# A DLRM tower spread over the next tile's quarters, its top layers taken for two tiles at once

## The diff under test

The layers z1 and z2 are still made once per tile, in the next tile's second quarter, but after chunk 2 and no longer after chunk 0. top1, top2 and y are made only once for two tiles, on 256 columns: top1 (two PSUM banks of two blocks) after chunk 0 of the third quarter, top2 after chunk 0 and y after chunk 2 of the fourth. The Gram's third block moves from chunk 5 to chunk 6, and the turn of the hidden layer on VectorE from after the fourth product of a quarter to after the second. On ScalarE, all steps of the tower and the hold of the next factor now stand ahead of the copies of the Gram's first block. Context loads and stores of y are made for 256 batches at once. The numbering of the shared banks' uses (not shown) follows the new order.

```diff
 TOP1, TOP2, CTX = 512, 256, 16
 M1, M2 = TOP1 // 128, TOP2 // 128
 
+PAIR = 2
+WIDE = PAIR * TILE
+MBANK = BANK // WIDE
...
@@ -59,18 +63,27 @@
 
 SETS = 3
 LEAD = 1
-HIDDEN_TURN_AT = 3
-GRAM_AT = {3: (0, 1), 5: (2,)}
-TOP2_AT = 4
+HIDDEN_TURN_AT = 1
+
+TOWER_AT = {(1, 2): "z", (2, 0): "top1", (3, 0): "top2", (3, 2): "y"}
+GRAM_AT = {3: (0, 1), 6: (2,)}
 
 
 def product_rows(c):
     return min(ROWS[PRODUCTS[c][0]], ROWS[PRODUCTS[c][1]])
 
 
-def ends_tile(n):
-
-    return n // QUARTERS - 1 if n % QUARTERS == 1 and n > 1 else None
+def tower_step(n, c):
+
+    tile, q = divmod(n - QUARTERS, QUARTERS)
+    step = TOWER_AT.get((q, c))
+    if tile < 0 or step != "z" and tile % PAIR == 0:
+        return None, None
+    return step, tile
+
+
+def half_of_pair(r):
+    return slice(r % PAIR * TILE, (r % PAIR + 1) * TILE)
 
 
 def number_aux_uses():
...
         gram_x = sb("gram_x", [128, HALF_F, TILE])
         w_mirror = gram_h[0:ROWS[0], 0:4, :].rearrange("r a c -> r (a c)")[:, 0:CHUNKS * HID]\
             .rearrange("r (c k) -> r c k", k=HID)
-        z1_ctx = sb("z1_ctx", [HID + CTX, TILE])
+        z1_ctx = sb("z1_ctx", [HID + CTX, WIDE])
         z1_odd = sb("z1_odd", [HID, TILE])
-        z2 = sb("z2", [128, TILE])
-        top1 = sb("top1", [128, M1, TILE])
-        top2 = sb("top2", [128, M2, TILE])
-        y_sb = sb("y_sb", [1, TILE])
+        z2 = sb("z2", [128, WIDE])
+        top1 = sb("top1", [128, M1, WIDE])
+        top2 = sb("top2", [128, M2, WIDE])
+        y_sb = sb("y_sb", [1, WIDE])
 
         held_ps = [pb(f"held_ps{s}", [128, QCOLS]) for s in range(2)]
...
@@ -222,7 +229,7 @@
                         if t + 3 < TILES:
                             load_ids(t + 3)
                     load_arrays(t, q)
-            sp.wait_ge(y_stored, 16 * TILES)
+            sp.wait_ge(y_stored, 16 * TILES // PAIR)
 
         @block.gpsimd
         def _(pool):
...
 
             def sum_z1(r):
                 dve.wait_ge(aux_copied, AUX["z1", r])
-                nc.vector.tensor_tensor(z1_ctx[0:HID, :], z1_ctx[0:HID, :], z1_odd[:], ALU.add)\
-                  .then_inc(z1_summed, 1)
+                half = z1_ctx[0:HID, half_of_pair(r)]
+                nc.vector.tensor_tensor(half, half, z1_odd[:], ALU.add).then_inc(z1_summed, 1)
 
             nc.vector.memset(hx[0][:, :, HID + FIELDS:2 * HID], 0.0).then_inc(cleared, 1)
             nc.vector.memset(x_diag[:].rearrange("p l a g f -> p (l a g f)"), 0.0).then_inc(cleared, 1)
@@ -297,8 +304,8 @@
                             turn_hidden(turned)
                 else:
                     turn_hidden(turned)
-                if n >= LEAD and ends_tile(n - LEAD) is not None:
-                    sum_z1(ends_tile(n - LEAD))
+                if n - LEAD > QUARTERS and (n - LEAD) % QUARTERS == 1:
+                    sum_z1((n - LEAD) // QUARTERS - 1)
             turn_hidden(TOTAL - 1)
             sum_z1(TILES - 1)
 
@@ -307,8 +314,8 @@
             def copy(out, in_):
                 return nc.scalar.activation(out, in_, ACT.Copy)
 
-            def load_ctx(r):
-                act.dma_start(z1_ctx[HID:, :], dense_t[:, r * TILE:(r + 1) * TILE]).then_inc(ctx_loaded, 16)
+            def load_ctx(pair):
+                act.dma_start(z1_ctx[HID:, :], dense_t[:, pair * WIDE:(pair + 1) * WIDE]).then_inc(ctx_loaded, 16)
 
             def hold(n, m):
 
...
                 if r == 0:
                     act.wait_ge(consts, 16 * len(CONSTS))
                 bank = aux_bank(("z1", r))
-                copy(z1_ctx[0:HID, :], bank[0:HID, 0:TILE])
+                copy(z1_ctx[0:HID, half_of_pair(r)], bank[0:HID, 0:TILE])
                 copy(z1_odd[:], bank[HID:2 * HID, 0:TILE]).then_inc(aux_copied, 1)
                 bank = aux_bank(("z2", r))
-                copy(z2[:], bank[:, 0:TILE]).then_inc(aux_copied, 1)
+                copy(z2[:, half_of_pair(r)], bank[:, 0:TILE]).then_inc(aux_copied, 1)
 
             def relu(out, bank, bias, ms):
-                for m in range(ms):
-                    last = nc.scalar.activation(out[:, m, :], bank[:, m * TILE:(m + 1) * TILE],
+                for k, m in enumerate(ms):
+                    last = nc.scalar.activation(out[:, m, :], bank[:, k * WIDE:(k + 1) * WIDE],
                                                 ACT.Relu, bias=bias[:, m:m + 1])
                 last.then_inc(aux_copied, 1)
 
             def take_top1(r):
-                relu(top1, aux_bank(("top1", r)), bias1, M1)
+                for k in range(M1 // MBANK):
+                    relu(top1, aux_bank(("top1", r, k)), bias1, range(k * MBANK, (k + 1) * MBANK))
                 if r + 1 < TILES:
-                    load_ctx(r + 1)
+                    load_ctx((r + 1) // PAIR)
 
             def take_top2(r):
-                relu(top2, aux_bank(("top2", r)), bias2, M2)
+                relu(top2, aux_bank(("top2", r)), bias2, range(M2))
 
             def take_y(r):
-                if r:
-                    act.wait_ge(y_stored, 16 * r)
+                pair = r // PAIR
+                if pair:
+                    act.wait_ge(y_stored, 16 * pair)
                 bank = aux_bank(("y", r))
-                copy(y_sb[:], bank[0:1, 0:TILE]).then_inc(aux_copied, 1)
+                copy(y_sb[:], bank[0:1, 0:WIDE]).then_inc(aux_copied, 1)
                 act.wait_ge(aux_copied, AUX["y", r])
-                act.dma_start(y[:, r * TILE:(r + 1) * TILE], y_sb[:]).then_inc(y_stored, 16)
+                act.dma_start(y[:, pair * WIDE:(pair + 1) * WIDE], y_sb[:]).then_inc(y_stored, 16)
 
             load_ctx(0)
             act.wait_ge(cleared, 1)
@@ -392,29 +401,28 @@
             hold(LEAD, 1)
             for n in range(TOTAL):
                 t, q = divmod(n, QUARTERS)
-                r = ends_tile(n)
                 ahead = n + LEAD
                 if ahead < TOTAL:
                     hold(ahead, 2)
                 if q % 2 == 0:
                     spread_x(t, q // 2, (0, 1))
-                if r is not None:
-                    take_z(r)
-                    take_top1(r)
+                if t and q == 1:
+                    take_z(t - 1)
+                if t and t % PAIR == 0 and q == 2:
+                    take_top1(t - 1)
+                if t and t % PAIR == 0 and q == 3:
+                    take_top2(t - 1)
+                    take_y(t - 1)
+                if ahead + 1 < TOTAL:
+                    hold(ahead + 1, 0)
                 if n:
                     take_gram(n - 1, 0)
-                if ahead + 1 < TOTAL:
-                    hold(ahead + 1, 0)
                 if n:
                     take_gram(n - 1, 1)
                 if ahead + 1 < TOTAL:
                     hold(ahead + 1, 1)
-                if r is not None:
-                    take_top2(r)
                 if n:
                     take_gram(n - 1, 2)
-                if r is not None:
-                    take_y(r)
                 if q % 2 == 0:
                     spread_x(t, q // 2, (2, 3))
             for b in range(len(GRAM_BLOCKS)):
...
                 last.then_inc(aux_ready, 1)
 
             def top1_step(r):
-                pe.wait_ge(ctx_loaded, 16 * (r + 1))
+                pe.wait_ge(ctx_loaded, 16 * (r // PAIR + 1))
                 pe.wait_ge(z1_summed, r + 1)
                 pe.wait_ge(aux_copied, AUX["z2", r])
-                bank = aux_bank(("top1", r))
                 for m in range(M1):
+                    k, col = divmod(m, MBANK)
+                    if col == 0:
+                        bank = aux_bank(("top1", r, k))
                     cols = slice(m * 128, (m + 1) * 128)
-                    out = bank[:, m * TILE:(m + 1) * TILE]
+                    out = bank[:, col * WIDE:(col + 1) * WIDE]
                     nc.tensor.matmul(out, wt1_z2[:, cols], z2[:], start=True, stop=False)
                     last = nc.tensor.matmul(out, wt1_z1_ctx[:, cols], z1_ctx[:], start=False, stop=True)
-                last.then_inc(aux_ready, 1)
+                    if col == MBANK - 1:
+                        last.then_inc(aux_ready, 1)
 
             def top2_step(r):
-                pe.wait_ge(aux_copied, AUX["top1", r])
+                pe.wait_ge(aux_copied, AUX["top1", r, M1 // MBANK - 1])
                 bank = aux_bank(("top2", r))
                 for k in range(M2):
-                    out = bank[:, k * TILE:(k + 1) * TILE]
+                    out = bank[:, k * WIDE:(k + 1) * WIDE]
                     for m in range(M1):
                         last = nc.tensor.matmul(out, wt2[:, m, k * 128:(k + 1) * 128], top1[:, m, :],
                                                 start=m == 0, stop=m == M1 - 1)
@@ -500,7 +511,7 @@
                 pe.wait_ge(aux_copied, AUX["top2", r])
                 bank = aux_bank(("y", r))
                 for m in range(M2):
-                    last = nc.tensor.matmul(bank[0:1, 0:TILE], wt3[:, m:m + 1], top2[:, m, :],
```

(29 more changed lines are left out.)

## The computation

```python
e = jnp.stack([tbl_f[ids[:, f]] for f in range(39)], axis=1)      # (2048, 39, 32)
conv1 = jnp.einsum('bid,bjd,ijk->bkd', e, e, W1)                  # k = 128
hidden1, final1 = conv1[:, :64, :], conv1[:, 64:, :]
conv2 = jnp.einsum('bid,bjd,ijk->bkd', e, hidden1, W2)            # k = 128
z = jnp.sum(jnp.concatenate([final1, conv2], axis=1), axis=2)     # (2048, 192)
h = jnp.concatenate([z, dense_ctx], axis=1)                       # (2048, 208)
h = jnp.maximum(h @ W_top1 + b_top1, 0.0)                         # 512
h = jnp.maximum(h @ W_top2 + b_top2, 0.0)                         # 256
y = h @ W_top3                                                    # (2048, 1)
```

## Baseline

| what | value |
|---|---|
| time before, median of 3 runs | 968.28 us (961.53 to 971.58) |
| profiled execution: its own time, its span | 960.74 us, 958.9 us |
| TensorE matmuls (PE), busy | 788.9 us, 82% |
| VectorE (DVE), busy | 605.2 us, 63% |
| ScalarE (ACT), busy | 600.3 us, 63% |
| GpSimd (POOL): 624 gathers of 944 ns, and idle between them with no releaser ("issue") | 589.3 us and 187.2 us |
| DMA engines' time taken by the packets of queue q1 (loads and stores) and q0 (gathers) | 68.7% and 7.1% of the span |
| TensorE's granted clock, mean | 0.964 of full speed |

### Profiler output for the unedited kernel

How to read it: one execution, slowest core, us unless ns; L and a number is a source line. 1 busy time by engine, 2 the same in 40 slices (tenths; PEclk the granted TensorE clock), 3 DMA queues, 4 the chain that set the end, 5 groups by cost and what they waited for, 6 DMA issues and landing times.

```text
span 958.9 us, 24603 instructions
## 1 busy us (share of the span) xinstructions
PE 788.9 (82%) x10048; PEld 552.6 (58%) x10048; DVE 605.2 (63%) x547; ACT 600.3 (63%) x1250; POOL 589.5 (61%) x628
## 2 busy tenths in 40 slices
PE   0025487989899998989899988999898999999996
PEld 0002355657575766666576756666574767676765
DVE  2026277585858586785849584867858495959630
ACT  0013166785858685876858574867757585868672
POOL 6777777777777777575776767576757757200000
PEclk9997788999999999999999999999999899999999
DMA  4368688888888888888888887888888888878400
GB/s 152 44 136 205 133 206 175 211 190 208 214 188 231 177 220 179 216 182 210 199 200 225 186 221 168 222 187 214 182 205 201 190 219 176 239 176 228 142 2 1
DMA packets 193140, 174.02 MB, mean 181 GB/s; under 512 B 146618, under 2 KB 157620, under 8 KB 192900
## 3 DMA queue, kind: packets, MB, share of 16 engines
q1 hardware_dynamic: 172516, 162.05, 68.7%
q0 software_dynamic: 19968, 10.26, 7.1%
q10 hardware_dynamic: 544, 0.14, 0.1%
HBM read 157.14 MB, written 15.21 MB: 180 GB/s over the span
## 4 chain that ended last, share of the span: by engine, by line
PE 42%; DMA 19%; SPq 12%; DVE 8%; ACT 8%; issue 7%; POOL 4%; ACTq 0%; DVEq 0%
DMA array<-x_fields 19%; PE hidden_ps L443 17%; PE aux_ps L458 9%; SPq L208 6%; PE aux_ps L473 6%; SPq L199 6%; PE aux_ps L468 4%; POOL x_rows L237 4%; DVE array L268 3%; DVE pairs L268 3%; PE aux_ps L495 2%; ACT held_ps L308 2%; ACT gram_h L308 2%; ACT gram_x L308 2%; PE aux_ps L485 1%
## 5 line engine op out<-in xcount | busy, mean ns | idle before, releaser
L237 POOL DMA_INDIRECT x_rows<-in_tbl,ids_sb x624 | 589.3, 944 | 234.0 <-issue 187.2
L268 DVE TENSOR_TENSOR array<-held_ps,array 117x1024 f32<-117x1024 f32 (+1 forms) x320 | 377.8, 1214 | 263.0 <-ACT held_ps L308 247.8
L443 PE MATMUL hidden_ps<-array,w_pair 117*32 117x256 f32 (+1 forms) x5120 | 331.6, 387 | 71.1 <-DVE array L268 71.1
L308 ACT ACTIVATE held_ps<-array 117x1024 f32<-117x1024 f32 x192 | 195.9, 1021 | 153.2 <-DMA array<-x_fields 136.4
L443 PEld LDWEIGHTS hidden_ps<-array,w_pair 117*32 117x32 f32 (+1 forms) x5120 | 156.9, 111 | 180.5 <-issue 88.0
L458 PE MATMUL aux_ps<-x_diag,hx 128*128 128x160 f32 x1024 | 178.0, 318 | 60.5 <-DVE hx L276 57.8
L458 PEld LDWEIGHTS aux_ps<-x_diag,hx 128*128 128x128 f32 x1024 | 146.6, 194 | 115.5 <-DVE hx L276 73.7
L308 ACT ACTIVATE gram_h<-aux_ps 64x240 f32<-64x240 f32 (+1 forms) x384 | 131.0, 341 | 55.1 <-PE aux_ps L458 49.7
L268 DVE TENSOR_TENSOR pairs<-held_ps,array 117x1024 f32<-117x1024 f32 x128 | 155.2, 1213 | 8.3 <-DMA array<-x_fields 7.9
L443 PE MATMUL hidden_ps<-pairs,w_pair 117*32 117x256 f32 x2048 | 142.9, 387 | 0.9 <-DVE pairs L268 0.9
L308 ACT ACTIVATE gram_x<-aux_ps 64x240 f32<-64x240 f32 (+1 forms) x384 | 132.4, 345 | 4.5
(11 more groups left out here) (20 smaller groups left out, 162.9 us busy)
## 6 DMA issues: line engine op xcount, KB each, us to landing
array<-x_fields SPq DMA_DIRECT2D x896, 156.0 KB
x_rows<-in_tbl,ids_sb POOLq DMA_INDIRECT x624
x_fields<-x_rows SPq DMA_DIRECT2D x64, 104.0 KB
x_fields<-x_rows SPq DMA_DIRECT2D x64, 76.0 KB
x_fields<-x_rows SPq DMA_DIRECT2D x64, 52.0 KB
w_second<-in_w_pairs SPq DMA_DIRECT2D x1, 1280.0 KB
w_final<-in_w_final SPq DMA_DIRECT2D x1, 640.0 KB
wt<-in_w_top SPq DMA_DIRECT2D x1, 512.0 KB
```

Source lines behind the costliest of these rows:

```text
L237: pool.indirect_dma_start(out=x_rows[p][:, f * DIM:(f + 1) * DIM], out_offset=None, in_=tables[f], in_offset=bass.IndirectOffsetOnAxis(ap= ...
L268: nc.vector.tensor_tensor(bufs[into][0:rows, :], factor[0:rows, :], bufs[sbuf_m][0:rows, :], ALU.mult).then_inc(products, 1)
L308: return nc.scalar.activation(out, in_, ACT.Copy)
L443: last = nc.tensor.matmul(hidden_ps[n % 2][KTILE * g:KTILE * (g + 1), h * half:(h + 1) * half], w_pair[0:rows, c, h * KTILE:(h + 1) * KTIL ...
```

## On the chip

Slower: a run takes 1.8% more time than it did.

The changed kernel takes 984.94 us (median of 4 runs, 977.30 to 988.62) beside 967.51 us for the kernel before (4 runs, 961.53 to 971.58): a ratio of 1.0175, with a 95% interval of 1.0089 to 1.0261. The forecast was 926 us, in a range of 900 to 958. A second timing, on another chip, gave a ratio of 1.0314 (1.0264 to 1.0363).

A forecast was written before the change was run, and what follows sets the result against it. TensorE was taken to pace the steady part: 4.4 us of waits plus 0.5 us from pairing, 4.9 of 54.6 us per tile, could go. Taking 2.8 us, 15 times, 42 us off 968 gave 926 us, range 900 to 958.

The forecast's parts named there:

- Step one: In the steady part TensorE paces, busy 49.3 of 54.6 us per tile; some 5 us per tile are waiting.
- Step two: In the tower's quarter ScalarE stays with z and top1, the next factor comes late, and VectorE stands 9.82 us.
- Step three: On ScalarE the next factor goes ahead of the Gram copies and no longer waits for top1; no separate size.
- Step four: Per tile of 54.6 us, GpSimd's gathers need 48.5 us and the DMA engines 46 us; a faster TensorE meets them.
- The way to the other side: ScalarE sits through top2 and y before the next factor, VectorE starves, loads run late; 2 us more per tile; chance 0.07.
- Smaller terms: Pairing top layers of two tiles on 256 columns saves an estimated 0.5 us per tile, launches and waits together.

## Review

### Why the prediction was wrong

**The main cause.** The queue of loads and stores set the pace, and not TensorE alone. That the loads decide the sign was shown by leaving half of their traffic out: the kernel before then took 903.7 us and the changed one 896.5 us, where with full loads the changed one was 1.75% slower (interval 0.9 to 2.6%; 3.1% on another chip). In the kernel before, the DMA engines were at 0.85 of their time over 200 to 900 us, with 0.86 to 0.92 in stretches in which only loads flowed. Once per tile the stores of the next tile hold the loads up, and the next factor comes some 12 us after the first load behind them. ScalarE waits for it in program order, with copies that TensorE needs behind it.

In the kernel before, TensorE had the whole tower in that quarter, 11.4 us of matmuls (7.0 z, 2.0 top1, 2.0 top2, 0.4 y, as the lines of its timeline follow one another), so it came late to the block of the Gram that needs those copies: in one tile followed in the trace 14.0 us after that load. The change left only z there. In the same place of the changed kernel TensorE was ready for the block 9.8 us after that load and stood 3.94 us, and its granted clock then fell to 0.57 (over 200 to 900 us from 0.98 to 0.94). Over 13 tiles it was idle for 3.6 us on average between 8 and 16 us after the load, where before it was 0.1 us. It did the other layers in quarters where the loads were then waiting for it to set buffers free: the DMA engines' share fell there to between 0.66 and 0.80. That the loss comes about in this way is read from the traces; no run took it apart.

**Step one, that TensorE paces the steady part and some 5 us per tile are waiting to be won: this failed.** TensorE's waits were real, and the two that the prediction named (for the turned hidden layer and for the Gram copies ahead of z1, 57 us in 700) went away. A wait of 65.0 us for Gram copies came in their place, since what TensorE waited for in the end was the load. In sum TensorE was idle for 70.5 us from 200 to 900 us, where it had been 58.9 us.

**Step two, that VectorE starved because ScalarE sat with z and top1: this failed.** VectorE's wait of 9.82 us in the tower's quarter was put down to ScalarE's late copy (the hold) of the next factor. But in that quarter the hold itself had waited 0.71 us for its load; it started 11.4 us after the first load behind the stores. In the changed kernel, where ScalarE comes to that hold 6.69 us too early, it started 11.3 us after, and with the hold put back behind the Gram's first copies 11.5 us after. Over 13 tiles ScalarE came earlier to the hold by some 6 us, and the hold itself only by 0.5 us (12.2 us after the load before, 11.7 us in the changed kernel). ScalarE's late arrival had been hidden behind the load, but for about half a microsecond.

**Step three, that the hold should go ahead of the Gram copies: this turned against the kernel.** The hold waits for the late load, ScalarE works in program order, and the copies behind it keep TensorE's third Gram block from its bank. Alone, in the kernel before, this order cost 1.4% (0.6 to 2.2%). When it was taken back in the changed kernel, the wait for the copies fell from 65.0 to 3.2 us, but the time on the same chip only by 0.6% (988.9 to 982.6 us), with intervals that overlap: top1, at the head of the third quarter, then waited for its bank (21.5 us) behind the same load. So in the changed kernel the order of the hold is the smaller part of the loss. The parts do not add up: each stands before or behind the same late load.

**Step four, that gathers and DMA engines leave room (48.5 and 46 us per tile): the second was mis-sized.** 46 us was worked out from a share of 76% over the whole span, as if 100% were to be had. The share in the steady part was 0.85, and 0.86 to 0.92 where loads flowed, so of the tile's 54.6 us the queue left little to win. The gathers' bound of 48.5 us per tile was not refuted: with half of the loads, 58% of the changed kernel's chain of work that ended last was gathers.

**The way to the other side**, which was given a chance of 0.07, named ScalarE sitting through top2 and y, late loads, and 2 us more per tile. The size came near: 56.4 us per tile for 54.6 us, in the profiled executions. ScalarE sat, but for loads, 120.9 us from 200 to 900 us, where it had been 35.5 us; for top1, top2 and y it waited 23.2 us, less than the 48.3 us before.

**Smaller terms.** Pairing was put, with waits, at 0.5 us saved per tile. top2 took 3.72 us for two tiles in place of twice 2.05 us, 0.4 us less per pair of tiles. Pairing makes the tiles uneven (from one turn of x to the next it is, mostly by turns, 49 to 56 and 58 to 60 us), but it does not cost: with pairing alone taken out, the kernel was slower still (4.0% over the kernel before, beside 3.1% with pairing on the same chip), at 54 to 56 us for every tile. Nor is it the early turn of the hidden layer that costs: with the turn put back, the kernel took 991 us, 2.5% over the kernel before.

**What stays open.** The changed kernel with the tower back in one quarter and all else left was not run, so the share of the tower's new place is not measured by itself. It rests on the traces and on what the order of the hold, the turn and the pairing leave over. The move of the Gram's third block from chunk 5 to chunk 6 was put back in no run, so it stays a rival for a part of the loss. A kernel without pairing and with the hold behind, in which the tower's new places, the early turn and the moved Gram block remain, was within the noise of the kernel before, 1.2% over it with an interval of -0.1 to 2.5%. It had the same dry place of TensorE (2.8 us), but less idle time in all. So the tower's new place alone is not shown to cost time.

### What to carry to other kernels

Before a wait of the busiest engine is booked as a gain, follow it to its end: who released the releaser, and how long after its own start did that happen? Read the DMA share of a stretch in which only loads flow: if the steady part shows nearly the same value (here 0.85 beside 0.86 to 0.92), suspect that the queue paces, however busy TensorE is, and leave out half of the bytes to find out. A lump of work in one place can be the filling of a gap; evened out, it can open the gap and take buffers from the transfers elsewhere.

### What the runs showed of the hardware

A stall cost TensorE more than its length. In the changed kernel, after 3.94 us of idle time the granted clock was 0.57 from 556 to 560 us and 0.50, the lower of its two levels (1.2 and 2.4 GHz), from 558 to 562 us; two matmuls of one form took 1.06 us there and 0.59 us after the clock had risen. The Trainium skill, on the page "TensorE: Matmul & The Clock Gate", section "What's actually happening", gives 1.2 GHz as the clock of an engine that has been idle; this trace agrees. From the kernel before to the changed one the clock over 200 to 900 us fell from 0.98 to 0.94, an estimate of 0.04 x 700 = 28 us at full clock, beside 11.6 us more of idle time (641.07 to 629.46 us busy). In the kernel with the hold ahead and no pairing TensorE was even idle for less time than in the kernel before (55.2 us beside 58.9), at a clock of 0.93, and that kernel took 4.0% longer.

Where the stores of x passed, in runs of 128 bytes, the DMA engines were at 0.48 to 0.51 of their time with 71 to 74 GB/s; where loads flowed it was 0.86 to 0.92 and 211 to 220 GB/s. The Trainium skill, on the page "DMA: Bandwidth & Descriptors", section "Specifications", says that transfers below 512 bytes do not reach the line rate. The low rate agrees: by these figures, 145 to 148 GB/s for a fully busy set of engines beside 239 to 255, an estimate. Why the engines were also idle for half of that time is not shown.
